# Row maxima of masked scores: the mask from a PE matmul to a fused DVE add-and-maximum, and later PE waits in the expert stages

## What was changed

In the first stage the mask of the maxima, `mask_q`, is kept in float32, and PE's mask matmul is gone; both score matmuls of a tile now start their half of the bank anew. DVE's one reduce over both heads becomes two fused instructions, one for each head: add the mask, write the sum back over the bank, and take the maximum of the row. The maximum comes out positive, and ACT's two copies of the transposed maxima multiply by -1. In the expert stages PE waits for each split tile of the hidden layer just ahead of its first matmul that reads it, and not for all four ahead of the second product.

```diff
-    mask_q, mask_k = sb("mask_q", [P, QW], BF16), sb("mask_k", [P, QW], BF16)
+    mask_q, mask_k = sb("mask_q", [P, QW]), sb("mask_k", [P, QW], BF16)
...
-                    copy(n, ("mT", 1), mT[:, :], NH // 2)
+                    copy(n, ("mT", 1), mT[:, :], NH // 2, scale=-1.0)
...
-                    copy(n, ("mT", 0), mT[:, :], NH // 2)
+                    copy(n, ("mT", 0), mT[:, :], NH // 2, scale=-1.0)
...
                     dve.wait_ge(full[at], JS.turn(i + 1, ("s", k)))
-                    V.tensor_reduce(nm[:, t, 2 * hp:2 * hp + 2], bank[at][:, 0:2 * QW].rearrange("p (h k) -> p h k", h=2),
-                                    AX.X, ALU.max, negate=True).then_inc(free[at], 1)
+                    apart(dve, S["dve_passed"])
+                    for e in range(2):
+                        of_head = bank[at][:, e * QW:(e + 1) * QW]
+                        ins = V.tensor_tensor_reduce(of_head, of_head, mask_q[:], 1.0, -3e38, ALU.add, ALU.max,
+                                                     nm[:, t, 2 * hp + e:2 * hp + e + 1])
+                    ins.then_inc(free[at], 1)
...
             pe.wait_ge(free[at], JS.turn(i, ("s", k)))
-            M.matmul(bank[at][:, 0:2 * QW].rearrange("p (h k) -> p h k", h=2), identb[:],
-                     mask_q[:].unsqueeze(1).broadcast_to([P, 2, QW]), start=True, stop=False)
             for e in range(2):
                 ins = M.matmul(bank[at][:, e * QW:(e + 1) * QW], QS[p][0:STACK, 2 * hp + e, t * P:(t + 1) * P],
-                               KS[p][0:STACK, hp, t * P:t * P + QW], start=False, stop=e == 1)
+                               KS[p][0:STACK, hp, t * P:t * P + QW], start=True, stop=True)
             ins.then_inc(full[at], 1)
...
                 transpose_rows(n + 1, (q + 1) % 2, 16 * (chunks_of * j + (q + 1) // 2 + 1))
-            for m in range(IT):
-                pe.wait_ge(free[J.bank(("h", m))], J.drained(n, ("h", m)))
             for t in range(TT):
                 k = J.bank(("o", t // 2))
                 if t % 2 == 0:
                     pe.wait_ge(free[k], J.turn(n, ("o", t // 2)))
+                    apart(pe, S["pe_passed"])
                 parts = [(m, hp, wp) for m in range(IT) for hp, wp in PASSES]
                 for m, hp, wp in parts:
+                    if t == 0 and (hp, wp) == PASSES[0]:
+                        pe.wait_ge(free[J.bank(("h", m))], J.drained(n, ("h", m)))
                     ins = M.matmul(bank[k][:, t % 2 * C:(t % 2 + 1) * C], h[:, hp, m, t * P:(t + 1) * P],
                                    w2[at][:, wp, m, :], start=(m, hp, wp) == parts[0], stop=(m, hp, wp) == parts[-1])
```

## The program it belongs to

```python
def _L0_attn_a_ref(x, ...):            # N_HEAD = 16, BUCKET = 64
    h = _ln(x, ln1_g, ln1_b)
    q, k, v = jnp.split(h @ w_qkv + b_qkv, 3, axis=-1)
    qb, kb, vb = (buck(q), buck(k), buck(v))
    kc = jnp.concatenate([kp, kb], axis=2)      # previous bucket, own bucket
    vc = jnp.concatenate([vp, vb], axis=2)
    scores = jnp.einsum('bnihd,bnjhd->bnhij', qb, kc) * scale
    mask = (j < BUCKET) | (j - BUCKET <= i)
    scores = jnp.where(mask, scores, -jnp.inf)
    attn = jax.nn.softmax(scores, axis=-1)
    ob = jnp.einsum('bnhij,bnjhd->bnihd', attn, vc).reshape(B, T, C)
    x = x + ob @ w_out + b_out
    h2 = _ln(x, ln2_g, ln2_b)
    m = gelu(h2 @ w1 + b1) @ w2 + b2
    return x + m

def _L0_ffn_ref(x, expert_embeddings, first_linear, second_linear):
    ...
    tokens = x_flat[index].reshape(E, expert_capacity, hidden)
    inter = jax.nn.relu(jnp.einsum('ech,eih->eci', tokens, first_linear))
    out = jnp.einsum('eci,ehi->ech', inter, second_linear) * vals[:, :, None]
    final = jnp.zeros((n_tokens, hidden), x.dtype).at[index].add(out.reshape(-1, hidden))
    return final.reshape(x.shape)
```

## Where the time went without the edit

| | |
|---|---|
| time before, median of 3 | 6685.22 us (6672.74 to 6697.23) |
| profiled execution, its time and span | 6668.44 us, 6666.5 us |
| mean granted PE clock | 0.962 |
| busy, share of the span | PE 92%, PEld 59%, DVE 55%, ACT 42%, POOL 25% |
| first stage, 600 to 2700 us: PE, DVE, ACT busy | 2040.74, 994.68, 801.51 us; granted clock 1.00 |
| expert stage, 3300 to 3450 us: PE, DVE, ACT busy | 141.34, 68.48, 53.26 us; granted clock 1.00 |

### Profiler output for the unedited kernel

How to read it: one execution, slowest core, us unless ns; L and a number is a source line. 1 busy time by engine, 2 the same in 40 slices (tenths; PEclk the granted TensorE clock), 3 DMA queues, 4 the chain that set the end, 5 groups by cost and what they waited for, 6 DMA issues and landing times. The chain is left out here.

```text
span 6666.5 us, 114056 instructions
## 1 busy us (share of the span) xinstructions
PE 6141.6 (92%) x35584; PEld 3964.3 (59%) x35584; DVE 3655.0 (55%) x9499; ACT 2777.8 (42%) x5345; POOL 1645.9 (25%) x1492
## 2 busy tenths in 40 slices
PE   4999999999999999987985999999999999999698
PEld 2666666666666666656873555555555555554587
DVE  3444444444444444433445677777777777775344
ACT  1333334333333333332331555555555555555233
POOL 1122222222222222122441122222222222221344
PEclk7999999999999999988997999999999999999799
DMA  8544455444445544403665455555555444442354
GB/s 202 112 100 97 97 107 109 98 100 96 93 86 95 96 92 87 77 20 95 141 124 92 92 102 98 100 101 99 100 100 93 85 83 83 86 84 45 76 97 86
DMA packets 480213, 638.12 MB, mean 96 GB/s; under 512 B 59693, under 2 KB 301763, under 8 KB 479654
## 3 DMA queue, kind: packets, MB, share of 16 engines
q1 hardware_dynamic: 418048, 562.49, 42.5%
q0 software_dynamic: 61632, 68.47, 5.9%
HBM read 342.27 MB, written 320.34 MB: 99 GB/s over the span
## 5 line engine op out<-in xcount | busy, mean ns | idle before, releaser
L1503 DVE TENSOR_REDUCE b_nm<-b_bank 128x1 f32<-128x512 f32 x2048 | 1296.4, 684 | 463.5 <-PE b_bank L1667 442.6
L1441 ACT ACTIVATE b_pr<-b_bank 128x512 f32<-128x512 f32 x2048 | 1109.4, 595 | 708.8 <-PE b_bank L1654 695.1
L724 DVE TENSOR_REDUCE l_nm<-l_bank 128x2 f32<-128x384 f32 x1024 | 542.6, 552 | 965.8 <-PE l_bank L860 911.2
L1654 PE MATMUL b_bank<-b_QS,b_KS 103*128 103x512 f32 x2048 | 852.5, 481 | 34.3 <-issue 21.3
L1667 PE MATMUL b_bank<-b_KS,b_QS 102*128 102x512 f32 x2048 | 770.3, 448 | 77.3 <-DVE b_nm L1503 51.3
L635 ACT ACTIVATE l_pr<-l_bank 128x384 f32<-128x384 f32 (+2 forms) x1280 | 531.2, 424 | 637.5 <-PE l_bank L833 627.9
L1667 PEld LDWEIGHTS b_bank<-b_KS,b_QS 102*128 102x128 f32 x2048 | 365.4, 193 | 661.3 <-issue 443.5
L1581 PE MATMUL b_bank<-b_pr,b_VP 128*32 128x512 f32 x4096 | 569.0, 629 | 0.2 <-ACT b_oT L1429 0.2
L1654 PEld LDWEIGHTS b_bank<-b_QS,b_KS 103*128 103x128 f32 x2048 | 374.8, 195 | 256.2 <-ACT b_pr L1441 140.3
L833 PE MATMUL l_bank<-l_QS,l_KS 97*128 97x384 f32 (+2 forms) x1280 | 522.4, 415 | 0.0
L937 PE MATMUL l_bank<-l_nT,l_w 128*128 128x512 f32 x1024 | 492.4, 604 | 18.1 <-issue 10.7
(11 more groups left out here) (230 smaller groups left out, 8881.3 us busy)
## 6 DMA issues: line engine op xcount, KB each, us to landing
l_QS<-d_q_parts SPq DMA_DIRECT2D x384, 128.0 KB, 7.7
l_KS<-d_k_parts SPq DMA_DIRECT2D x384, 128.0 KB, 8.0
b_QS<-d_q_parts SPq DMA_DIRECT2D x384, 128.0 KB, 7.0
b_KS<-d_k_parts SPq DMA_DIRECT2D x384, 128.0 KB, 7.5
e_x<-d_queue SPq DMA_DIRECT2D x64, 520.0 KB, 4.1
d_q_parts<-l_parts SPq DMA_DIRECT2D x64, 512.0 KB, 2.7
d_k_parts<-l_parts SPq DMA_DIRECT2D x64, 512.0 KB, 2.7
d_q_parts<-b_parts SPq DMA_DIRECT2D x64, 512.0 KB, 2.7
```

The source lines that it names most:

```text
L724: V.tensor_reduce(nm[:, t, 2 * hp:2 * hp + 2], bank[at][:, 0:2 * QW].rearrange("p (h k) -> p h k", h=2), AX.X, ALU.max, negate=True).then_ ...
L1441: A.activation(pr[:, slot % 2, 2 * (u % 2) + s, :], bank[k][:], ACT.Exp).then_inc(free[k], 1)
L1503: V.tensor_reduce(nm[:, t, h:h + 1], bank[at][:], AX.X, ALU.max, negate=True).then_inc(free[at], 1)
L1654: M.matmul(bank[k][:], KS[p][0:ROWS + 1, 2 * g + e, kt * P:(kt + 1) * P], QS[p][0:ROWS + 1, HG * g + 2 * e + s, :], start=True, stop=True) ...
```

## Timing with the edit

Faster: a run takes 2.3% less time than it did.

| | before | after |
|---|---|---|
| time, median of 4 | 6685.72 us (6672.74 to 6697.23) | 6532.73 us (6519.76 to 6544.33) |
| ratio, 95% interval | | 0.9771 (0.9742 to 0.98) |
| span of the profiled execution | 6666.5 us | 6539.5 us |

The change saves 153 us, 2.3%. Lines of the page after: the span, the busy time of the engines, then groups with busy time, mean ns of one, and idle time before them.

The account below looks back on a forecast made before the run. The prediction took PE to set the pace in the first stage and lead in the expert stages; 164 - 15 - 5 + 45 = 189 us turned 6685 into 6496 us, with 6440 to 6590 us eight times in ten.

Parts of the forecast that it names:

- its 144: First stage: 164 us from 1024 mask matmuls taken off PE, less 15 us given back and 5 us for PE waits.
- A mask matmul holds PE up by 0.16 us: First stage, PE: 0.37 us between mask matmul starts, at most 0.19 us the mask's own; 0.16 us taken, not 340 ns.
- less 15 for waits on ACT and 5 for DVE: First stage: 15 us given back in sparse units waiting for ACT's exponentials, 5 us for PE waits made by DVE's passes.
- DVE has room for two passes a tile: First stage, DVE under half busy: two passes of 360 ns, 170 ns more per tile, 174 us in all, fit.
- The way to a slower kernel: First stage: fused pass costs about 1.1 us, not 0.36; DVE becomes the limit, kernel near 6780 us; slower 0.06.
- The hole in the expert stages is 49.3 us, of which 45 are saved: PE's hole before the second product, released by DVE's last low part, should close with nine matmuls ahead: 45 us saved.

## Review

### Why the time fell, and why by less than the sum in the first stage

**What made the kernel faster.** Two things. PE bounds both kinds of stage, and the change took 1024 mask matmuls off it in the first stage, some 87 us of the 153; and it took 0.97 us of waiting out of each of 64 chunks of the expert stages, 60 to 66 us. The second number was measured by itself: with the later waits alone the kernel took 6611.03 us, 0.9901 of the time before (0.9862 to 0.9939), which is 66 us, and the distances between its chunks add up to 60 us less. The first is the rest, and the trace agrees: the first stage is 85.6 us shorter.

The forecast was 6496 us, in a range of 6440 to 6590; the time is 6532.73. The direction and the mechanism held. Two terms of the sum were mis-sized, in opposite directions: the first stage gave 57 us less than its 144, the expert stages 15 to 21 more than their 45. That the total is off by only 37 us is in part luck, as the two errors work against each other.

**Step by step.**

*A mask matmul holds PE up by 0.16 us, and not by the 340 ns of its record.* This held where products with 128 columns of weights stand on both sides. Before the change two tiles and the products after them repeated every 4.21 us (starts of the mask matmul at 1520.93 and 1525.14). The timeline of PE after the change, two tiles in each row of four matmuls:

```profile
1482.87 0.78 PE L862 MATMUL l_bank<-l_KS,l_QS 96*128 96x192 f32 x4
...
1486.76 0.78 PE L862 MATMUL l_bank<-l_KS,l_QS 96*128 96x192 f32 x4
```

3.89 us, so 0.32 us less for two tiles. The Trainium skill ("Perfetto Trace Analysis", Identifying the Most-Contended Engine) warns that matmul busy time is not a good measure of how close TensorE is to its peak, because matmuls are pipelined. The busy time of the records misleads here too: the group of mask matmuls with 348.4 us of it gave less than 100 us of time.

*So 1024 of them are 164 us, less 15 for waits on ACT and 5 for DVE.* This step failed: the first stage gave 87 us and not 144. The price of the clean spot does not hold at every place. The starts of the transposed score matmuls give the length of each unit (40 a period, numbered from 0, the last with the feed-forward part behind it); over the 26 periods of the loop in each trace a period became 2.85 us shorter, where 0.16 times 32 is 5.12. These are one execution each: in the kernel with the later waits alone, whose first stage is that of the kernel before, a period was already 0.14 us shorter. What stands between, the first two points being the places of the tiles (0.9 of the 2.3 us):

- *Eight tiles of a period lie behind the products with 32 columns of weights.* Seven of their units can be read alone (the eighth, 15, lies where PE waits for y): 12.70 us together before and 12.19 after. A tile gained 0.07 us there, 0.6 us a period less than forecast. PE's timeline before and after shows first a tile ahead of transposes with 128 columns, then one behind the products:

```profile
937.05 0.34 PE L857 MATMUL l_bank<-l_mask_q,l_identb 128*128 128x384 bf16 x1
937.10 0.50 PE L860 MATMUL l_bank<-l_KS,l_QS 96*128 96x192 f32 x2
937.43 0.60 PE L160 MATMUL l_bank<-l_ident,l_rows 128*128 128x128 f32 x4
```
```profile
910.59 0.37 PE L862 MATMUL l_bank<-l_KS,l_QS 96*128 96x192 f32 x2
910.79 0.60 PE L160 MATMUL l_bank<-l_ident,l_rows 128*128 128x128 f32 x4
```
```profile
704.54 0.34 PE L857 MATMUL l_bank<-l_mask_q,l_identb 128*128 128x384 bf16 x1
704.57 0.50 PE L860 MATMUL l_bank<-l_KS,l_QS 96*128 96x192 f32 x2
705.00 0.24 PE L831 MATMUL l_bank<-l_mask_k,l_identb 64*64 64x128 bf16 x1
```
```profile
688.37 0.47 PE L862 MATMUL l_bank<-l_KS,l_QS 96*128 96x192 f32 x2
688.77 0.24 PE L835 MATMUL l_bank<-l_mask_k,l_identb 64*64 64x128 bf16 x1
```

  A tile ahead of wide work went from 0.38 us to 0.20; one behind the products from 0.46 to 0.40. The order matters: with the tiles ahead of the products those seven units took 11.75 us, 0.44 less, 14 us in all. The time of that kernel, 6513.76 us, is 10 us under the changed kernel's by the ratios to the kernel before (0.9756 and 0.9771), too little to stand clear of noise by itself. That the exposed weight load is the reason (191 ns for the scores' weights, 97 ns for the mask's in the records) fits both, and is not shown by itself.

- *Two tiles lie in the shadow of a chain.* Ahead of the feed-forward part PE transposes the maxima into bank 7, ACT copies them out, and the first product writes the same bank; the two tiles between only fill the wait. From the transposes to the product it was 1.76 us (706.21 to 707.97) and stayed 1.76. The timeline after:

```profile
689.98 0.60 PE L897 MATMUL l_bank<-l_ident,l_nm 128*8 128x128 f32 x4
690.34 0.68 PE L862 MATMUL l_bank<-l_KS,l_QS 96*128 96x192 f32 x4
691.74 1.95 PE L939 MATMUL l_bank<-l_nT,l_w 128*128 128x512 f32 x4 [0.73 <-ACT l_mT L623]
```

  0.32 us a period, 10 us in all. At unit 34 PE's wait for ACT's exponentials grew by another 0.18 us (from 0.27 to 0.45), 6 us in all, where 15 were set aside for such waits.

- *At the loop's jump PE's first unit became longer.* In each second period unit 0 went from 2.36 us to 3.28, where the others lost 0.18; PE waits there for nothing that the profile shows ("issue"). After the change, one of the eight projection matmuls comes late:

```profile
984.69 1.70 PE L903 MATMUL l_bank<-l_wqkv,l_hT 128*128 128x256 f32 x7
986.60 0.48 PE L903 MATMUL l_bank<-l_wqkv,l_hT 128*128 128x256 f32 x1 [0.21 <-issue]
```

  Before, all eight ran in 1.91 us. On average unit 0 gives 0.5 us a period less than forecast. The three other kernels without the mask matmul have 3.02 to 3.22 us there, those with it at most 2.62. What holds the instructions up is open. Some 0.25 us seem to come back, since PE waits less for DVE's addition to y at units 13 to 16 (unit 13 fell from 2.08 to 1.31 us in each second period); but the kernel with the later waits alone had 1.60 there, so part of that is the difference of one execution from another.

- *PE's clock was at half in more places.* Between 300 and 2700 us the records of the granted clock have 15 stretches at 1.2 GHz, 51 us in all, where there were 4 with 13.7 us. Unit 20, just after 16 router matmuls of 8 columns, took over 1 us longer than usual in 11 of 26 periods, and in 4 before. Its four projection matmuls take 3.26 us in one period and 1.90 in another; the windows (PE, PEld, DVE, ACT and POOL busy, granted clock, DMA) hold 0.56 and 1.00:

```profile
755.10:758.30 3.20, 3.20 (x8) 1.19 (x6) 1.86 (x10) 0.39 (x1) 0.00 (x0) 0.56 0.28 106
1102.20:1105.40 3.20, 3.20 (x21) 1.83 (x21) 2.39 (x11) 1.62 (x4) 0.00 (x0) 1.00 0.29 109
```

  That is 0.4 us a period in this pair of traces. It differs from execution to execution: unit 20 was slow in 3, 6 and 8 of 26 periods in the other kernels that keep the mask matmul, and in 8, 10 and 4 in the other ones without it. The count of all half-clock stretches was 4, 5, 8 and 9 with it and 10, 13, 15 and 16 without, one execution of each. That is a pattern, and not a cause that was tried.

The four points come to 1.8 us of the missing 2.3, and 0.4 more lies in the feed-forward part, which gave 1.8 us where 2.24 were left.

*DVE has room for two passes a tile.* Right. Its busy time in 2000 us of the first stage rose from 47% to 55%. With the fused pairs alone, PE's mask kept, the kernel took 1.0015 of the time before, 10 us; with no mask and the plain reduce it took 6519.82 us, 13 us under the changed kernel by the medians and 3 by the ratios, and its periods in the first stage were as long (86.87 and 86.84 us). So DVE's longer work is not what took the gain. The estimate was 720 ns for a tile's two passes, and the trace has 600 to 740. The way to a slower kernel, 1.1 us for a pass, did not come about: 384 ns, and 140 ns more to read the maximum out. The Trainium skill ("VectorE: DVE Perf Modes", Two Vector instructions with no wait between them) says that an operation which also writes out its accumulator is two instructions. The trace agrees: DVE has 3072 instructions more, 4096 for 1024.

*The hole in the expert stages is 49.3 us, of which 45 are saved.* Right in kind, too small: 66 us by the times, 60 by the trace. The listed idle time counts from the end of the last transpose's record, and a matmul can start before the record ahead of it ends, as the starts show. From the first transpose to the second product's first matmul it was 1.78 us and is 0.79, and a chunk became 0.97 us shorter in the mean, against 0.77 us of listed idle time.

**A rival that fell.** The path of y, the rows to which the attention's output is added (a load behind fourteen other DMA issues, 9.4 us to landing, POOL's addition, DVE's addition, PE's transposes) hangs on the period's start and not on PE's units, and seemed to take the gain back. With the load first the changed kernel took 6498.35 us, 25 us less; but the kernel before gained 34 us by the same edit (6647.18 us, 0.9949 of its time). The path is a cost of both.

### What to carry to other kernels

Before a matmul is taken out, price it by the distance between the starts around it, and do so at each kind of place where it stands: between wide products, behind narrow ones, and ahead of a wait. Here one place gave 0.16 to 0.18 us, another 0.07, another nothing, and 87 us came of the 144 forecast. Price a hole in PE's work by starts too, as its listed idle time leaves out the tail of the matmul ahead of it; and move a wait to the first reader of each part where other work can stand in front, which here was worth 1% for two lines. Before a path is blamed for a missing gain, take it away in the kernel before as well.

### What was not expected of the hardware

The fused add-and-maximum over 192 columns of a bank is cheap: 0.32 us from one to the next, 384 ns and 140 ns in the records. And PE's granted clock was at half in more places in the kernels that stream no mask: 10 to 16 stretches in 2400 us of the first stage against 4 to 9 in those that do, one execution of each. In the changed kernel 10 of its 15 stretches fall on unit 20, behind router matmuls that the change does not touch. Why is open.
